# Routing-weight rows of the first expert pair spread from SBUF, and a second-up addition moved ahead of a shared one

### What is the reference?

```python
h = h + attn(layernorm(h))                       # 1568 tokens of 256
x = layernorm(h)
scores = sigmoid(x @ gate_w.T)
# top 4 of 8 groups, then top 8 of 32 experts per token
combine = (one_hot(tki, E) * tkw[..., None]).sum(1)      # [t, 32] routing weights
g = silu(einsum('th,eih->tei', x, w_gate))
u = einsum('th,eih->tei', x, w_up)
routed = einsum('tei,ehi->th', g * u * combine[:, :, None], w_down)
shared = silu(x @ sh_gate.T) * (x @ sh_up.T) @ sh_down.T  # two shared experts' worth
out = h + routed + shared
```

### Which lines change?

Two edits. In the SyncE program, the rows of pair 1 for blocks 2 and 3 are no longer read from the DRAM copy: `load_kept` issues four transfers that read one partition of `comb_sb` and write it to 128 partitions of `comb`, in front of and behind the store, which stays for the later pairs; the wait for the store moves behind the loads of the next pair's operand sums and raw weights. In the VectorE program, in the first half of pair 1 alone, `second_ups` stands ahead of the addition of the shared pair's last block instead of behind it.

```diff
--- before.py
+++ after.py
@@ -506,19 +506,30 @@
                     sp.wait_ge(s_weighted_done, 2 * (BLOCKS * (p - 1) + b + 1))
                     load_comb(p + (b + 2) // BLOCKS, (b + 2) % BLOCKS)
 
-            store_comb(1)
-            sp.wait_ge(s_stored, 16 * 2)
+            def load_kept(b):
+
+                sp.wait_ge(s_weighted_done, 2 * (b - 1))
+                for e in range(2):
+                    row = (b - 2) * EXPERTS + e
+                    sp.dma_start(comb[b % 2][:, e * BT:(e + 1) * BT],
+                                 comb_sb[row:row + 1, :].rearrange("p (o c) -> p o c", o=1).broadcast_to([1, P, BT])).then_inc(s_comb_in[b % 2], 16)
 
             def pair_ahead(p, w):
                 comb_ahead(p, range(1))
-                if isinstance(p, int) and p == 1:
-                    sp.wait_ge(s_y_ready, BLOCKS)
                 load_sums(p + 1, 1 - w)
                 comb_ahead(p, range(1, 2))
                 load_weights(p, w)
                 comb_ahead(p, range(2, BLOCKS))
 
-            pair_ahead(1, 1)
+            sp.wait_ge(s_comb_kept, 2)
+            load_kept(2)
+            store_comb(1)
+            load_kept(3)
+            sp.wait_ge(s_y_ready, BLOCKS)
+            load_sums(2, 0)
+            load_weights(1, 1)
+            sp.wait_ge(s_stored, 16 * 2)
+            comb_ahead(1, range(2, BLOCKS))
             pair_ahead(2, 0)
             with sp.Fori(1, PAIRS // 2 - 1) as q:
                 for w in (1, 0):
@@ -1428,10 +1439,11 @@
                         split_low(1 - w, G0, 1, 0, 3 * p + 1, s_wsplit_lo)
                         split_low(1 - w, G1, 2, 2, 3 * p + 2, s_wsplit_lo)
                 if first:
+                    second_ups(done, n0)
                     add_down(BLOCKS - 1, BLOCKS - 1, again=False)
                 else:
                     add_down((2 * half - 2) % BLOCKS, n0 - 2)
-                second_ups(done, n0)
+                    second_ups(done, n0)
                 for e in range(2):
                     first_up(done, e)
                 for e in range(2):
```

### Where does the old version spend its time?

The page is one execution under the profiler, slowest core; times in us unless marked ns, Lnnn a source line. Parts: engine busy times, 40 slices in busy tenths (PEclk is TensorE's granted clock), DMA queues, the critical chain, the costliest instruction groups (busy, mean ns, idle before and its releaser), DMA issues.

```text
span 745.6 us, 17363 instructions
## 1 busy us (share of the span) xinstructions
PE 730.7 (98%) x5784; PEld 713.4 (96%) x5784; DVE 553.0 (74%) x1375; ACT 368.5 (49%) x783; POOL 369.4 (50%) x375
## 2 busy tenths in 40 slices
PE   8899999999999999999999999999999999999998
PEld 8889999999999998999889999999999999999997
DVE  7886778777777763389968677786867768687776
ACT  6576222122222225876655565645556465565643
POOL 5619998935737417767733333333333433333332
PEclk9999999999999999999999999999999999999999
DMA  8401665525133301002155443444434443354323
GB/s 286 166 1 58 201 228 191 182 108 196 57 113 122 134 2 43 1 1 47 65 186 176 161 133 109 164 164 163 132 111 169 163 163 109 124 179 163 122 67 107
DMA packets 43729, 94.49 MB, mean 127 GB/s; under 512 B 4640, under 2 KB 22176, under 8 KB 43680
## 3 DMA queue, kind: packets, MB, share of 16 engines
q1 hardware_dynamic: 43248, 93.06, 36.2%
q10 hardware_dynamic: 432, 0.79, 0.3%
HBM read 75.25 MB, written 18.58 MB: 126 GB/s over the span
## 4 chain that ended last, share of the span: by engine, by line
PE 89%; DVE 7%; ACT 2%; issue 1%; DMA 1%; ACTq 0%; DVEq 0%
PE bank L545 15%; PE bank L547 14%; PE bank L546 14%; PE bank L916 11%; PE bank L918 10%; PE bank L917 10%; PE bank L661 4%; PE bank L691 3%; PE bank L666 3%; PE bank L648 2%; DVE moving_parts L1008 1%; DMA gated_heads<-in_w_tok 1%; PE bank L586 1%; PE bank L578 1%; DVE work L1338 1%
## 5 line engine op out<-in xcount | busy, mean ns | idle before, releaser
L1990 POOL TENSOR_TENSOR gated_heads<-gated_heads,weights_tok_out 128x392 f32<-128x392 f32 x128 | 129.6, 1032 | 242.1 <-ACT gated_heads L1770 197.7
L1365 DVE TENSOR_TENSOR token_store<-bank,token_store 128x392 f32<-128x392 f32 x134 | 69.1, 557 | 81.9 <-PE bank L547 81.9
L1770 ACT ACTIVATE gated_heads<-bank 128x392 f32<-128x392 f32 x128 | 61.0, 513 | 104.4 <-PE bank L918 103.6
L545 PE MATMUL bank<-moving_parts,weights_tok_out 128*128 128x392 f32 x240 | 84.1, 351 | 0.5 <-DVE moving_parts L1008 0.5
L1579 ACT ACTIVATE work<-bank,small 128x392 f32<-128x392 f32 x32 | 18.9, 589 | 119.0 <-DVE gated_heads L1209 118.5
L545 PE MATMUL bank<-xn_hi,weights_even 128*128 128x392 f32 x160 | 57.8, 361 | 0.0
L546 PE MATMUL bank<-xn_hi,weights_even 128*128 128x392 f32 x160 | 54.6, 341 | 0.0
L547 PE MATMUL bank<-xn_lo,weights_even 128*128 128x392 f32 x160 | 54.3, 339 | 0.0
L1738 ACT ACTIVATE bank<-bank 128x392 f32<-128x392 f32 x64 | 29.7, 482 | 43.4 <-PE bank L918 43.1
L547 PE MATMUL bank<-moving_parts,weights_even 128*128 128x392 f32 x144 | 49.2, 341 | 0.0
L546 PE MATMUL bank<-moving_parts,weights_even 128*128 128x392 f32 x144 | 48.9, 340 | 0.0
(11 more groups left out here) (241 smaller groups left out, 2349.7 us busy)
## 6 DMA issues: line engine op xcount, KB each, us to landing
weights_tok_out<-comb_dram SPq DMA_DIRECT2D x128, 196.0 KB, 3.5
weights_raw<-in_w_ffn SPq DMA_DIRECT2D x17, 768.0 KB, 6.1
weights_raw<-in_w_qkvg SPq DMA_DIRECT2D x8, 512.0 KB, 4.7
sum_in_even<-in_w_ffn SPq DMA_DIRECT2D x8, 512.0 KB, 4.5
weights_raw<-in_w_ffn SPq DMA_DIRECT2D x8, 512.0 KB, 4.2
operand_sums<-sum_in_even SPq DMA_DIRECT2D x8, 512.0 KB, 2.6
operand_sums<-sum_out_even SPq DMA_DIRECT2D x8, 512.0 KB, 2.6
operand_sums<-weights_raw SPq DMA_DIRECT2D x8, 512.0 KB, 4.4
```

The lines of the kernel that those rows point to most:

```text
L545: pe.matmul(dst, wl, xh, start=first, stop=False)
L1365: ins = dve.tensor_tensor(acc(b, m), bank[first_bank + m][:, 0:BT], acc(b, m), ALU.add)
L1770: act.activation(silu_g[t][e], bank[e if t == 0 else 2 + e][:, 0:BT], ACT.Silu).then_inc(s_silu_done, 1)
L1990: pool.tensor_tensor(weighted[t][e], silu_g[t][e], comb[t][:, e * BT:(e + 1) * BT], ALU.mult).then_inc(s_weighted_done, 1)
```

### What were the times without the change?

| | before |
|---|---|
| median of the runs | 747.11 us |
| the profiled execution's time | 747.81 us |
| its span | 745.6 us |
| TensorE busy | 730.7 us (98%) |
| VectorE busy | 553.0 us (74%) |
| ScalarE busy | 368.5 us (49%) |
| GpSimd busy | 369.4 us (50%) |
| share of TensorE in the chain that ended last | 89% |

### What happened to the run time?

The kernel now needs 3.5% more time.

| | before | after |
|---|---|---|
| median of the runs | 747.15 us (4 runs) | 773.77 us (4 runs, 771.49 to 775.51) |
| ratio | | 1.0349, 95% interval 1.0332 to 1.0365 |
| span of the profiled execution | 745.6 us | 773.3 us |
| TensorE's holes from 345 to 430 us, together | 2.5 us | 27.2 us |
| granted TensorE clock, mean | 0.999 | 0.98 |

The kernel became 26.6 us slower, 3.5%. First the waits of TensorE between 345 and 430 us in the changed kernel: engine and line, what was waited for, us in total, times, longest. Line 927 is the first products of a half pair.

What follows compares the result with a forecast made beforehand. TensorE, busy for 98% of the span, was taken to bound the kernel, so only idle time could be won. Terms 0.96 + 0.72 = 1.68 us took 747.11 to about 745.5 us, range 744.6 to 747.0 us.

Steps and rivals of the forecast that it cites:

- the moved addition: First half of pair 1: closes TensorE's 0.50 us hole, but TensorE waits 0.5 us longer in the second; counted as nothing.
- the one on the operand-sum loads: Third hole, after pair 1: operand sums issued about 1 us earlier, spreads largely out of their way; wins back 0.96 us.
- The strongest way to the other side: Spreads read one SBUF partition slowly, operand sums land later: 3 us more in third hole, about 749.4 us; slower 0.10.
- The worth of early routing weights: Around pair 1, SBUF spreads avoid the store and its landing: third hole 0.96 us, fourth 0.72 us, together 1.68 us.

### Why was the prediction wrong?

**The main cause: four spreads that each read one SBUF partition 128 times.** They made the kernel 26.6 us slower, 773.77 for 747.15 us. They move 27 GB/s with the DMA engines 80 to 90% busy, 7.4 us for each 196 KB (two of them from 389.51 to 404.35 us). From issue to landing they took 17.7 us at the median, where the rows read from DRAM in the kernel before took 5.3 us in the same stretch. Replacing only the source by a table tile of 128 partitions, with everything else of the change kept, brought the kernel from 773.77 to 745.0 us. With the new loads alone and the additions in their old order, one run took 775.32 us, so the moved addition has no part in the loss. Alone behind the end of the kernel, six such spreads took 45.8 us, six from a DRAM row 6.3 us, six from 128 partitions at most 5.8 us.

**Where the time went.** TensorE's hole between pairs 1 and 2 grew from 0.96 to 26.2 us. It ended when the operand sums landed (issued at 395.77 us, landed at 409.07 us, TensorE at 409.18 us), since these queue behind the spreads. Moving the sums ahead of the spreads mends little: that kernel took 769.71 us in its one run. There the routing weights of block 2 and block 3 still reach GpSimd 10 and 20 us late (388.81 for 379.17 us, 403.74 for 384.08 us), and TensorE waits 8.5 and 10.6 us for what VectorE makes of them. In the changed kernel another 2.1 us went to the clock: behind the hole the granted clock was 0.50 (1.2 GHz), and 24 matmuls took 6.6 instead of 4.5 us at 1.00 (2.4 GHz). The Trainium skill, TensorE: Matmul & The Clock Gate, section What's actually happening, tells of these two levels. The trace agrees, with granted clocks of 0.50 and 1.00. Another 1.2 us of the profiled execution stands ahead of the first expert pair, where a wait was 0.9 us longer and the granted clock was 0.57 from 28 to 32 us; the change touches nothing there.

**The step that failed** is the one on the operand-sum loads, that "they are now issued about 1 us earlier and with the spreads largely out of their way"; it was to win back TensorE's hole between pairs 1 and 2, 0.96 us, on the way to 745.5 us. Neither half came true. The last sums were issued at 395.77 us, 21 us later than the 374.79 us of the kernel before, and all four spreads stood ahead of them, so that the hole grew by 25.2 us instead. The step took for granted that a spread from SBUF costs no more than one from DRAM. The timeline rows it was worked out from stood for two kinds of transfer, DRAM to 128 partitions and 64 partitions to DRAM; none read a single SBUF partition. The four rows spread here are partitions 0, 1, 32 and 33. Six loads of the same size at the end of the kernel moved 27 GB/s from one partition, 97 GB/s from 16 neighbouring ones, 195 and 192 GB/s from 16 partitions 4 and 8 apart, and 180 GB/s from 32 neighbouring ones. The Trainium skill, SBUF — State Buffer, section Door 1: The DMA port swizzle, says that a DMA's rate goes by how many of 16 ports its partitions lie behind, 435 GB/s for all 16, and that partitions 0 to 3 and 32 to 35 share one. Worked out from that page, an estimate: 27 GB/s for one port, 109 GB/s for the 4 ports of 16 neighbours, 218 GB/s for the 8 ports of 16 partitions 4 or 8 apart or of 32 neighbours, and 29.5 us for the 4 x 200,704 B of the four spreads. The measured rates come in the page's order, 27 GB/s as it has it and the wider ones 11 to 17% below its figures, and the spreads kept the queue busy from about 373 to 404 us.

**What was seen but priced wrongly.** The strongest way to the other side was named: the copies of one partition's row are read slowly and the sums land later. The mechanism is the one that the runs showed, but it had 3 us added to the hole, about 749.4 us in all, and slower stood at a chance of 0.10. The measured addition was 25.2 us. Three microseconds came from no row, so the rate of that read, which decided the case, was left as a guess.

**What held.** The moved addition was given nothing, and it is worth nothing: alone it gave 747.41 us against 747.3 us, as the hole of 0.50 us went into the next one (0.32 to 1.00 us). The worth of early routing weights was sized about right, too: 0.96 + 0.72 = 1.68 us predicted for two holes, the one between pairs 1 and 2 and the next one. With the source of 128 partitions both were gone, and the kernel gained 0.29% (0.16 to 0.41%), about 2.2 us; that kernel doesn't use the routing weights in these two blocks, so it shows what a fast source would be worth and is no way to have it. The same order of loads from DRAM, with the store first, brought nothing: 749.31 us. There the block 3 weights came early enough to close the second of these holes, but the operand sums came later and the first was 2.13 us. The profiled execution of that kernel was 0.8 us late at 330 us already, with a granted clock of 0.58 from 28 to 32 us, and only 0.2 us more was lost behind that; so the new order costs 0.2 to 2.0 us.

### What carries over to other kernels?

A DMA is priced by its source as well as its bytes: a row spread over 128 partitions out of one SBUF partition moved 27 GB/s here, out of DRAM 211 GB/s, and "no trip through DRAM" isn't by itself faster. A slow transfer also costs what is queued behind it, so ask what TensorE waits for next, and add the work at the low clock behind a long wait (2.1 us here). When a rival mechanism turns on a rate that no row shows, its price is open, and the range and the chances have to say so.

### What did the runs show that was not expected?

- The number of source partitions alone is not what counts: 16 neighbouring ones gave 97 GB/s, 16 that are 4 apart 195 GB/s, and 32 neighbouring ones only 180 GB/s.
- The DMA share says busy, not moving: 0.86 at 27 GB/s and 0.79 at 287 GB/s. Share and GB/s have to be read together.
- Issuing itself gets longer behind slow transfers: the 98 KB store took 4.61 us to issue and the operand sums 7.3 to 7.5 us each, against 0.5 to 0.6 us before.
- Small differences between two kernels can stand far ahead of the change: a longer wait and the low clock from 28 to 32 us made TensorE 1.2 us late at 330 us in the changed kernel. Why some executions have it and others not stays open.
- Whether two spreads out of partitions far apart would run beside each other, if they stood in different queues, wasn't tried.
